# A graph layer's late products: units of 2048 columns, some tiles in three fp32r passes, and a tail in halves

## The diff under test

The stage after the search is written anew, unrolled, in units of 128 x 2048 (a quarter of a tile, 1 MB), read into six slots. Of the six lagged tiles the last four, and of each late group tiles 1 and 3, go through three fp32r passes: ScalarE rounds a unit to an upper part, VectorE writes the rest in place of the raw unit, and TensorE multiplies upper by upper, upper by y2's rest, and rest by upper. The other tiles stay in fp32. `turn` now adds into the product's own PSUM place; ScalarE weights the gathered rows and does the last scaling; VectorE sums the weighted rows in two adds and uses bn_stats. The last tile of the last group is computed column half by column half, and the tail after it runs for each half. The first unit's load is issued before the search ends; the last group of y2 is loaded separately from the rest.

```diff
-    TILE_OF = TILES1 - LOW
-    TILE_LATE = TILE_OF - BEHIND
+    LAGGED = EARLY * SUPERS - BEHIND
+    RAW_SLOTS, UPPER_SLOTS = 6, 4
+    UNITS_OF = PER // 2
+    SPLIT_TILES = (0, 2)
+    RAW_LAG = 2
+
+    UNITS = [(i, EARLY * SUPERS - LAGGED + i - (EARLY - 1) * SUPERS, EARLY - 1, k, i >= RAW_LAG)
+             for i in range(LAGGED) for k in range(UNITS_OF)]
+    UNITS += [(LAGGED + g, g, EARLY + j, k, j in SPLIT_TILES)
+              for g in range(SUPERS) for j in range(LATE) for k in range(UNITS_OF)]
+    SPLIT_UNITS = [u for u, unit in enumerate(UNITS) if unit[4]]
+    SPLIT_NO = {u: n for n, u in enumerate(SPLIT_UNITS)}
+    GROUP_UNITS = LATE * UNITS_OF
+    LAG_UNITS = LAGGED * UNITS_OF
+
+    def group_unit(u):
+        return (u - LAG_UNITS) // GROUP_UNITS, (u - LAG_UNITS) % GROUP_UNITS
+
+    Y2_SPLIT_AT = {LAG_UNITS - 10 + 2 * j if j < LATE - 1 else LAG_UNITS - 3: j for j in SPLIT_TILES}
+    Y2_SPLIT_NO = {j: n for n, (u, j) in enumerate(sorted(Y2_SPLIT_AT.items()))}
+    WEIGHT_AT = {k: 8 for k in range(UNITS_OF, 2 * UNITS_OF)}
+    WEIGHED = {k: sum(WEIGHT_AT.get(i, 0) for i in range(k)) for k in range(GROUP_UNITS + 1)}
+
+    def parts(g):
+        return ((0, PER),) if g < SUPERS - 1 else ((0, PER // 2), (PER // 2, PER))
+
+    def part_no(g, first):
+        return g + 1 + (first > 0)
 
...
-        y2_late = at("y2_late", A, [P, LATE * SB])
-        near_sum, total_t, row_out, row_sq = (
-            at(f"late{i}", A + (LATE + i) * SB * WORD, [P, SB]) for i in range(4))
-        gathered = [at(f"gathered{i}", B + i * PER * K * F * WORD, [P, PER * K * F]) for i in range(2)]
-        late_ring = at("late_ring", C, [P, 2 * 2 * HCOLS])
+        y2_late = at("y2_late", D + LATE * SB * WORD, [P, LATE * SB])
+        y2_late_l = at("y2_late_l", D + LATE * SB * WORD, [P, LATE * SB], fp32r)
+        y2_late_h = at("y2_late_h", D, [P, LATE * SB], fp32r)
+        y2_lagged = at("y2_lagged", E + (HCOLS + 2 * SB) * WORD, [P, SB])
+        total_t = at("total_t", E + (HCOLS + 2 * SB) * WORD, [P, SB])
+        row_out = at("row_out", E + (HCOLS + 3 * SB) * WORD, [P, SB])
+        gathered = [at(f"gathered{i}", B + i * PER * K * F * WORD, [P, K, PER * F]) for i in range(2)]
+        raw_at_unit = [E, *(C + i * 2 * SB * WORD for i in range(4)), E + 2 * SB * WORD]
+        unit_raw = [at(f"unit_raw{i}", raw_at_unit[i], [P, 2 * SB]) for i in range(RAW_SLOTS)]
+        unit_lower = [at(f"unit_lower{i}", raw_at_unit[i], [P, 2 * SB], fp32r) for i in range(RAW_SLOTS)]
+        unit_upper = [at(f"unit_upper{i}", A + i * 2 * SB * WORD, [P, 2 * SB], fp32r) for i in range(UPPER_SLOTS)]
+        near_sum = at("near_sum", 6 * ROWS, [P, PER * F])
         y2_h = at("y2_h", 6 * ROWS, [P, 2, HALF * F], fp32r)
...
+            def load_unit(u):
+                q, ii, gg, k, split = UNITS[u]
+                if u >= RAW_SLOTS:
+                    sp.wait_ge(s_udone, u - RAW_SLOTS + 1)
+                source = adj_in[(ii * SUPERS + gg) * 2 + k // 2:(ii * SUPERS + gg) * 2 + k // 2 + 1, :,
+                                k % 2 * 2 * SB:(k % 2 + 1) * 2 * SB]
+                sp.dma_start(unit_raw[u % RAW_SLOTS][:, :], source.rearrange("a p n -> p (a n)")
+                             ).then_inc(s_unit[u % RAW_SLOTS], 16)
...
+            def store(g):
+                for first, last in parts(g):
+                    sp.wait_ge(s_done, part_no(g, first))
+                    sp.dma_start(out[:, g * SB + first * F:g * SB + last * F], row_out[:, first * F:last * F]).then_inc(s_out, 16)
+
+            sp.wait_ge(s_piece, (2 * BEHIND - 1) * PIECES + PIECES // 2)
+            load_unit(0)
+            sp.wait_ge(s_chunk, BLOCKS * PER - 1)
+            sp.dma_start(y2_lagged[:, :].rearrange("p (b f) -> p b f", f=F),
+                         y2_view[EARLY - 1:EARLY, :, :, :].rearrange("a p b f -> p (a b) f")).then_inc(s_y2now[0], 16)
+            sp.wait_ge(s_chunk, BLOCKS * PER)
+            for u in range(1, RAW_SLOTS - 1):
+                load_unit(u)
             sp.wait_ge(s_piece, 2 * BEHIND * PIECES)
...
+            load_unit(RAW_SLOTS - 1)
+            for u in range(RAW_SLOTS, len(UNITS)):
+                if u == 9:
+                    load_late(EARLY, SUPERS - 1)
+                if u == 11:
+                    store_group(SUPERS - 1)
+                if u == 13:
+                    sp.wait_ge(s_y2st, 16 * SUPERS)
+                    load_late(SUPERS - 1, SUPERS)
+                if u == 15:
+                    load_x(0)
+                    load_x(1)
+                g, k = group_unit(u)
+                if g >= 2 and k == 2:
+                    store(g - 2)
+                    load_x(g)
+                load_unit(u)
             store(SUPERS - 2)
             store(SUPERS - 1)
-            sp.wait_ge(s_out, 16 * SUPERS)
+            sp.wait_ge(s_out, 16 * (SUPERS + 1))
...
+            def upper_unit(u):
+                n = SPLIT_NO[u]
+                act.wait_ge(s_unit[u % RAW_SLOTS], (u // RAW_SLOTS + 1) * 16)
+                if n < UPPER_SLOTS:
+                    act.wait_ge(s_at, BLOCKS - 1)
+                else:
+                    act.wait_ge(s_uused, n - UPPER_SLOTS + 1)
+                    act.wait_ge(s_ulow, n - UPPER_SLOTS + 1)
+                nc.scalar.copy(unit_upper[n % UPPER_SLOTS][:, :], unit_raw[u % RAW_SLOTS][:, :]).then_inc(s_uup, 1)
...
+            def weight(g, first, last):
+                if first == 0:
+                    act.wait_ge(s_gath[g % 2], (g // 2 + 1) * 16 * PER * K)
+                for n in range(first, min(last, PER * K)):
+                    b, k = n // K, n % K
+                    rows = gathered[g % 2][:, k, b * F:(b + 1) * F]
+                    w = nc.scalar.mul(rows, rows, sim[:, g * PER + b, k:k + 1])
+                    if n == PER * K - 1:
+                        w.then_inc(s_wgt, 1)
+
+            def norm_root(g, first, last):
+                act.wait_ge(s_eps, part_no(g, first))
+                nc.scalar.activation(stat[:, 2, first:last], stat[:, 1, first:last], ACT.Sqrt).then_inc(s_nroot, 1)
+
+            def normalize(g, first, last):
+                act.wait_ge(s_shift, part_no(g, first))
+                for b in range(first, last):
+                    rows = row_out[:, b * F:(b + 1) * F]
+                    done = nc.scalar.activation(rows, rows, ACT.Identity, bias=stat[:, 0, b:b + 1], scale=stat[:, 3, b:b + 1])
+                done.then_inc(s_done, 1)
+
             distance_root(SUPERS - 1)
             similarity(SUPERS - 1)
             degree_root(SUPERS - 1)
-
-            with act.Fori(0, SUPERS) as g:
-                act.wait_ge(s_norm, g * 8 + 7)
-                nc.scalar.activation(stat[:, 2, :], stat[:, 1, :], ACT.Sqrt).then_inc(s_nroot, 1)
+            for u in range(len(UNITS)):
+                if u in SPLIT_NO:
+                    upper_unit(u)
+                if u in Y2_SPLIT_AT:
+                    upper_late(Y2_SPLIT_AT[u])
+                g, k = group_unit(u)
+                if g >= 1 and k == 6:
+                    norm_root(g - 1, 0, PER)
+                if g >= 0 and k in WEIGHT_AT:
+                    weight(g, WEIGHED[k], WEIGHED[k + 1])
+                if g >= 1 and k == 8:
+                    normalize(g - 1, 0, PER)
+            for first, last in parts(SUPERS - 1):
+                norm_root(SUPERS - 1, first, last)
+                normalize(SUPERS - 1, first, last)
 
         @block.vector
...
+            def lower_unit(u):
+                n = SPLIT_NO[u]
+                dve.wait_ge(s_uup, n + 1)
+                nc.vector.tensor_tensor(unit_lower[u % RAW_SLOTS][:, :], unit_raw[u % RAW_SLOTS][:, :],
+                                        unit_upper[n % UPPER_SLOTS][:, :].bitcast(fp32), ALU.subtract).then_inc(s_ulow, 1)
...
+            def pair_near(g):
+                dve.wait_ge(s_wgt, g + 1)
+                rows = gathered[g % 2]
+                nc.vector.tensor_tensor(rows[:, 0:2, :], rows[:, 0:2, :], rows[:, 2:4, :], ALU.add).then_inc(s_nhalf, 1)
+
+            def sum_near(g):
+                dve.wait_ge(s_nhalf, g + 1)
+                if g > 0:
+                    dve.wait_ge(s_turn, g)
+                rows = gathered[g % 2]
+                nc.vector.tensor_tensor(near_sum[:, :], rows[:, 0, :], rows[:, 1, :], ALU.add).then_inc(s_nsum, 1)
+
+            def totals(g, first, last):
+                if g == SUPERS - 1 and first == 0:
+                    dve.wait_ge(s_half_done, 1)
+                else:
+                    dve.wait_ge(s_udone, LAG_UNITS + (g + 1) * GROUP_UNITS)
+                if g > 0:
+                    dve.wait_ge(s_dense, g)
+                at_ps = (EARLY * SUPERS + g) % 2 * SB
+                nc.vector.tensor_tensor(total_t[:, first * P:last * P], conv2_t[:, g * SB + first * P:g * SB + last * P],
+                                        prod_ps[:, at_ps + first * P:at_ps + last * P], ALU.add).then_inc(s_added, 1)
+
...
+            def rows_of(g, first, last):
```

(244 more changed lines are left out.)

106 lines of the change are left out of this document (13 added, 93 removed).

## What the kernel has to compute

```python
def _lap_mul(A, x):
    d = 1.0 / jnp.sqrt(jnp.sum(A, axis=-1))
    return d[:, None] * (A @ (d[:, None] * x))
z = leaky_relu(_lap_mul(A, x) @ W1 + b1, negative_slope=0.1)
sq = jnp.sum(z * z, axis=-1)
d2 = jnp.maximum(sq[:, None] + sq[None, :] - 2.0 * (z @ z.T), 0.0)
S = jnp.exp(-jnp.sqrt(d2 + 1e-10) / (2.0 * sigma))
ranks = jnp.argsort(jnp.argsort(-S, axis=-1), axis=-1)
S = jnp.where(ranks < k, S, 0.0)
out = _lap_mul(S + A, x) @ W2 + b2
x = _layernorm(x + out, axis=-1)
```

## Baseline

| | us |
|---|---|
| median of 3 runs | 2839.67 (2836.65 to 2846.79) |
| profiled execution | 2838.22, span 2836.4 |
| busy: PE / PEld / DVE / ACT / POOL | 2620.5 / 1610.1 / 2235.2 / 1034.5 / 819.2 |
| mean granted clock of TensorE | 0.985 of full speed |
| DMA over the span | 702.75 MB, mean 248 GB/s |

### Its profile

How to read it: one execution, slowest core, us unless ns; L and a number is a source line. 1 busy time by engine, 2 the same in 40 slices (tenths; PEclk the granted TensorE clock), 3 DMA queues, 4 the chain that set the end, 5 groups by cost and what they waited for, 6 DMA issues and landing times.

```text
span 2836.4 us, 24580 instructions
## 1 busy us (share of the span) xinstructions
PE 2620.5 (92%) x9690; PEld 1610.1 (57%) x9690; DVE 2235.2 (79%) x873; ACT 1034.5 (36%) x1173; POOL 819.2 (29%) x711
## 2 busy tenths in 40 slices
PE   0579898899999998989999999999999899999998
PEld 0234343444678875556777777777777644444443
DVE  6888888987778877999999999999999912553344
ACT  0000000000656664446766666666767500000000
POOL 0000000000000000005555655565555407775500
PEclk9989999999999999999999999999999999999999
DMA  9899999997989880004343434343334489999983
GB/s 400 371 419 398 419 379 384 402 398 281 358 322 359 348 334 8 1 8 133 113 126 114 137 114 126 112 137 115 118 121 122 150 326 398 359 341 348 343 327 143
DMA packets 96520, 702.75 MB, mean 248 GB/s; under 512 B 12850, under 2 KB 26210, under 8 KB 63138
## 3 DMA queue, kind: packets, MB, share of 16 engines
q1 hardware_dynamic: 86914, 680.13, 63.6%
q0 software_dynamic: 9504, 21.22, 2.3%
HBM read 692.83 MB, written 8.47 MB: 247 GB/s over the span
## 4 chain that ended last, share of the span: by engine, by line
PE 60%; DVE 7%; DMA 1%; SPq 0%; ACT 0%; issue 0%; POOL 0%; DVEq 0%
PE score_ps L1138 23%; PE prod_ps L1009 18%; PE prod_ps L1183 10%; PE prod_ps L1090 6%; DVE top_at L857 3%; DVE top L853 3%; PE score_ps L1131 3%; DMA late_ring<-adj_tiles 1%; PE score_ps L1219 1%; PE score_ps L1210 1%; DMA ring<-adj_tiles 0%; DMA y_rows<-x_y 0%; SPq L466 0%; PE score_ps L1066 0%; PE score_ps L1076 0%
## 5 line engine op out<-in xcount | busy, mean ns | idle before, releaser
L519 POOL TENSOR_TENSOR lower_quarters<-quarters,upper_piece 128x512 fp32r<-128x512 f32 x416 | 530.5, 1298 | 416.4 <-ACT upper_piece L642 416.4
L1009 PE MATMUL prod_ps<-late_ring,y_late 128*128 128x512 f32 x1024 | 442.0, 592 | 2.9 <-DMA late_ring<-adj_tiles 2.9
L1009 PE MATMUL prod_ps<-ring,y 128*128 128x512 f32 x672 | 313.0, 624 | 54.8 <-DMA ring<-adj_tiles 54.8
L1138 PE MATMUL score_ps<-z_h 128*128 128x512 f32 x1024 | 354.6, 427 | 0.0
L669 ACT COPY scores_even<-score_ps 128x1024 f32<-128x1024 f32 x256 | 259.3, 1015 | 208.5 <-PE score_ps L1138 193.4
L669 ACT COPY scores_odd<-score_ps 128x1024 f32<-128x1024 f32 x256 | 259.1, 1015 | 208.4 <-PE score_ps L1138 189.4
L710 DVE TENSOR_TENSOR half_sum<-ring 128x4096 f32<-128x4096 f32 x57 | 252.2, 4425 | 102.0 <-DMA ring<-adj_tiles 102.0
L1009 PEld LDWEIGHTS prod_ps<-late_ring,y_late 128*128 128x128 f32 x1024 | 193.4, 190 | 241.4 <-issue 239.5
L1138 PE MATMUL score_ps<-z_l,z_h 128*128 128x512 f32 x1024 | 323.2, 397 | 0.0
L1138 PE MATMUL score_ps<-z_h,z_l 128*128 128x512 f32 x1024 | 317.7, 392 | 0.0
L853 DVE MAX8 top<-scores_odd 128x8 f32<-128x8192 f32 x32 | 278.1, 8692 | 28.1 <-ACT scores_odd L669 28.1
(11 more groups left out here) (125 smaller groups left out, 2882.4 us busy)
## 6 DMA issues: line engine op xcount, KB each, us to landing
ring<-adj_tiles SPq DMA_DIRECT2D x170, 2048.0 KB
late_ring<-adj_tiles SPq DMA_DIRECT2D x76, 2048.0 KB
quarters<-adj_tiles SPq DMA_DIRECT2D x208, 512.0 KB, 4.0
park<-adj_tiles SPq DMA_DIRECT2D x14, 2048.0 KB
x_y<-x_part SPq DMA_DIRECT2D x12, 512.0 KB, 4.0
y<-x_part SPq DMA_DIRECT2D x8, 512.0 KB, 10.6
work<-d_row POOLq DMA_DIRECT2D x8, 512.0 KB, 9.1
y_rows<-x_y SPq DMA_DIRECT2D x8, 512.0 KB, 5.5
```

The costliest lines, as they stand in the source:

```text
L519: nc.gpsimd.tensor_tensor(lower_quarters[:, b, at_c], quarters[:, b, at_c], upper_pieces[i % UP][:, :].bitcast(fp32), ALU.subtract).then_i ...
L1009: last = nc.tensor.matmul(place(c * BANK), stationary(b), moving(b * SB + c * BANK), start=start and b == 0, stop=stop and b == HALF - 1)
L1138: last = nc.tensor.matmul(score_ps[:, n % 4 * BANK:(n % 4 + 1) * BANK], still[:, t * P:(t + 1) * P], moving[:, n * BANK:(n + 1) * BANK], s ...
```

## A guess before measuring

The prediction took TensorE to bound the kernel from the search's end at about 2257 us. Its sum was 2839.7 - 57 (passes) - 10 (start) - 6 (tail) + 8 (stalls) = 2775 us, range 2755 to 2806.

## Timing with the edit

New time over old: 0.985, so faster.

The changed kernel takes 2797.36 us (median of 4 runs, 2793.41 to 2798.25) against 2838.16 us for the kernel before: ratio 0.985, 95% interval 0.9827 to 0.9873. It is 41 us faster, where 65 had been forecast.

A forecast was written before the change was run, and what follows sets the result against it.

The forecast's parts named there:

- the stalls: Stage after the search: 8 us added for waits on transfers, which need some 376 GB/s and leave little slack.
- The passes less the stalls: Stage after the search: three-pass tiles save 2.9 us each, about 57 us, against 8 us of added transfer waits.
- The average of a group: Late groups: about 53 us each, needing some 376 GB/s of transfers, where 399 was seen with queues full.
- The casts fit beside weights and sums: Late groups: eight casts of 1.91 us on ScalarE and eight of 2.29 us on VectorE fit beside other work.
- The start, 10 us: After the search, 14 us of waiting on loads: an early first unit and smaller transfers recover about 10 us.
- the tail, 6 us: After the last sum: the 16 us run, in halves with fewer VectorE steps, gets 6 us shorter.
- The way to the other side: After the search: transfers keep only 329 GB/s, 187 MB take 568 us, ending near 2840 us; same 0.02, slower 0.02.

## Afterwards

### Why the prediction's time held and its sum did not

**The main cause.** The kernel is 41 us faster, half of it by the passes and half by the rewriting around them. With every unit of the new stage in fp32 the kernel took 2819.6 us, 20 less than before; the three passes took it to 2797.4, 22 less again. That the passes gave no more has one main reason: in the four lagged tiles they cost time, since the transfers were full there and VectorE's subtractions for the passes held up GpSimd's gathers until TensorE stood for 12.3 us. With those four tiles back in fp32, and 11.6 us more for TensorE, the kernel took 2785.4 us, 12 less than with the passes. The 2797.4 us lie within the range of 2755 to 2806, but 22 us above the forecast of 2775, and they do so in the main because the stalls were 35 us and not 8.

**The passes less the stalls, 57 - 8 = 49 us: 22 were measured.** The passes' work was sized well: a matmul of 512 columns takes 0.227 us in the new stage too, TensorE's busy time fell by 52 us, and a group with nothing to wait for takes 52.8 us, 5.7 less for its two tiles than the 58.5 in fp32. The term that failed is the stalls. Against the new stage with all units in fp32, the 20 tiles should have saved some 57 us, and the stage became 21.8 shorter (552.4 to 530.6). The other 35 us went in three places:

- *Lagged tiles, 11 us of 11.6 not collected.* From the end of the search to the last lagged product the changed kernel needs 84.4 us, and with these tiles in fp32 85. In this stretch the gathers, y2's last group and x's rows travel beside the units; the transfers run at 401 GB/s, full, and set the pace. The Trainium skill (SBUF — State Buffer, section "A bandwidth-pool intuition that's wrong (but worth ruling out)") puts HBM to one core at about 358 GB/s, half of the stack's bandwidth; this trace, with one core running the kernel, shows 401, and the measurement decides.
- *Group 0, 13 us: 12.3 us of standing, and passes at the lower clock.* Up to its `turn` it took 48.5 us, with all units in fp32 41.2, and its two tiles in passes should have saved 5.7 of these. The passes' subtractions held up the gathers: GpSimd needed up to 3.03 us for a gather instead of 0.94, each held one ending 0.8 to 0.9 us after VectorE's instruction. The gathers of group 0 landed too late, ScalarE stood 20.3 us at their weights, and the casts of the next tile stood behind. The clock granted over this group was 0.86 of full on the average: the first two four-matmul passes after the wait took 2.08 and 1.90 us instead of 1.07, as at 1.2 and not 2.4 GHz. With the lagged tiles in fp32 the gathers took 0.94 us at the median, at equally full transfers, and the wait was gone; the stretch up to the last product shrank from 530.6 to 514.7 us. The Trainium skill (SBUF — State Buffer, section "SBUF: two separate sides") says that VectorE and GpSimd share a port pair as an exclusive lock, which a VectorE operation with two SBUF inputs takes against a GpSimd one that reads SBUF. The trace agrees: 1.22 us of subtracting two SBUF operands held a gather to 1.82 us, and 1.22 us of adding an operand in PSUM left one at 0.94. That it is this lock, and not another one that orders them alike, no run shows.
- *Groups with gathers, 11.2 us in all.* Six groups took 53.5 to 56.8 us from `turn` to `turn`, the last one, without gathers beside it, 52.8. With the lagged tiles in fp32 7.2 us of the 11.2 are left; what took the other 4 was not followed up, though one group, of 56.8 us, stood partly at the lower clock (0.97 granted). The store of finished rows and x's next rows, 1 MB, lay between a group's second and third unit, and VectorE does the sum that `dense` needs only after the fourth unit's subtraction. With the rows issued behind the fourth unit as well, five groups took 53.1 us each and not 54.3. Without the gathers, and with the rows ahead, they took 53.0: neither of the two alone costs it, and that it is the sum of their traffic is inferred from this.

With the lagged tiles in fp32 and either relief, 41.8 us are had of the some 46 that the 16 late tiles should save; the rest was not followed up.

**The stalls, 8 us, were put to the right resource for two of these places.** The transfers account for the 11 us of the lagged tiles and, as far as the two reliefs show, for the 6 us that five groups got back. The average of a group, 376 GB/s against 399, was a fair warning, but an average over a group says nothing of the 1 MB ahead of one unit, or of a stretch that is already full. The third place, GpSimd held up by VectorE, had no term in the sum.

**"The casts fit beside weights and sums": right by busy time, wrong by order.** ScalarE was busy 19.4 of 48.5 us in group 0 and still made TensorE wait, since the casts stood behind the weights in its program. Moving `dense` two units later showed the same from another side: ScalarE's root then stood ahead of the weights, every group took 56.0 us, and the kernel 2812.3.

**The start, 10 us, and the tail, 6 us, were right.** The waits of the start, put at 14 us, were 9.9 us of TensorE before the first lagged tile and 2.9 before the first late one; most of the second transfer, 13.05 us long, lay beside work. From the search's end to the first late product the kernel before needed 97.1 us (2353.88 - 2256.82) and the new stage in fp32 85.0 us, 12 less. From the last sum the tail fell from 15.9 to 9.3 us.

**The way to the other side,** transfers at 329 GB/s for all that is left and 2840 us, did not come: that rate was what TensorE asked for in that stretch, in which it was busy all 70 of 70 us, not what the transfers could give, as 401 in the lagged tiles shows.

### What to carry to other kernels

Before work of a bound engine is traded for casts, look at the stretch's transfers: where they are full already, the trade returns nothing (four tiles: some 11 us saved on paper, 0.6 in the stretch). Check beside what GpSimd issues its gathers; here VectorE's operations on two SBUF operands took a gather from 0.94 to as much as 3.03 us, with nothing to show in VectorE's own time (2.29 us as before). And place an in-order engine's waits for late data behind the work that others need soon, with small transfers queued behind the units that a chain waits for.

### What the runs showed that was not expected

- A gather instruction of GpSimd, 0.94 us alone, took up to 3.03 us beside a 2.29 us subtraction of VectorE. It was held when VectorE's instruction with two operands in SBUF had begun before it, and then ended 0.8 to 0.9 us after that. The kernel before shows the same on a small scale: 13 of its 256 gathers were held, to 1.14 to 1.81 us, each ending 0.82 us after such an instruction, here with a broadcast operand. Where a gather began at the same moment as a 0.69 us multiplication by a broadcast operand, as at 2422.00 us there, it took 0.94 us. Additions with one operand in PSUM held none.
- More work for the bound engine made the kernel faster: with the lagged tiles back in fp32, 11.6 us more of matmuls and 12 us less of time.
- Two unlike reliefs, 1 MB moved behind two units or 192 gathers left out, gave the same 53.0 to 53.1 us a group, 54.3 without them.
